# Four of 32 convolution steps summed on TensorE instead of VectorE

## The diff under test

Steps k = 0, 3, 6 and 9 get no `reduce`. TensorE sums their `Z` with eight accumulating products with the identity into the bank `pg`, and ScalarE copies the bank into `oT`. The order of the calls on each engine is part of the change.

```diff
+PE_SUMS = (0, 3, 6, 9)
+        def summed(k):
+            return sum(i < k for i in PE_SUMS)
+        def z_free(eng, k):
+            if k in PE_SUMS:
+                eng.wait_ge(s["z_used"], summed(k + 1))
+            else:
+                eng.wait_ge(s["o_ready"], k + 1 - summed(k + 1))
+        def o_complete(eng, g):
+            eng.wait_ge(s["o_ready"], NP_ * (g + 1) - summed(NP_ * (g + 1)))
+            eng.wait_ge(s["o_copied"], summed(NP_ * (g + 1)))
...
+            def o_copy(k):                                  # ScalarE
+                if k not in PE_SUMS:
+                    return
+                g, p = k // NP_, k % NP_
+                act_e.wait_ge(s["z_used"], summed(k + 1))
+                act_e.activation(oT[:, g % 2, :, 2 * HD * p:2 * HD * (p + 1)].rearrange("l e (a j) -> l a e j", a=2),
+                                 pg[:, 0:P].rearrange("l (a e j) -> l a e j", a=2, j=HD), ACT.Copy).then_inc(s["o_copied"], 1)
...
             for b in range(GB):
+                o_copy(b)
                 k_evac(1, b)
                 q_evac(1, b)
...
             q_sums(2)
+            o_copy(4)
             q_squares(2)
+            o_copy(5)
             act_e.wait_ge(s["sw_in"], 64)
...
             q_coef(2)
             query(2, 0)
+            o_copy(6)
             for g in range(1, G):
                 t = g - 1
...
+                    o_copy(NP_ * g + p - 1)
                     if p == 2:
                         token_rows(t)
...
                 if k >= 2:                                  # VectorE, mult
-                    dve.wait_ge(s["o_ready"], k - 1)
+                    z_free(dve, k - 2)
...
                 k = NP_ * g + p                             # VectorE, reduce
+                if k in PE_SUMS:
+                    return
...
+            def z_sum(k):                                   # TensorE
+                if k not in PE_SUMS:
+                    return
+                pe.wait_ge(s["y_used"], k + 1)
+                if summed(k):
+                    pe.wait_ge(s["o_copied"], summed(k))
+                z = Z[:, k % 2].rearrange("l e j i -> l (e j) i")
+                for i in range(HD):
+                    ins = pe.matmul(pg[:, 0:P], ident[:], z[:, :, i], start=(i == 0), stop=(i == HD - 1))
+                ins.then_inc(s["z_used"], 1)
...
             def out_tr(t, half):
-                pe.wait_ge(s["o_ready"], NP_ * t + NP_)
+                o_complete(pe, t)
...
             for p in range(NP_):
                 conv(0, p)
+                if p >= 2:
+                    z_sum(p - 2)
                 if 2 <= p < 6:
                     k_tr(1, p - 2)
                     q_tr(1, p - 2)
             conv(1, 0)
+            z_sum(NP_ - 2)
             for g in range(1, G):
...
                         conv(g + 1, 0)
+                    z_sum(NP_ * g + p - 1)
                     if p == 0:
                         out_tr(t, 0)
```

More of the change, by code:

```diff
@@ L213, in flamingo_block @@
             stats_ready rq_ready nbq_ready q_ready q_first k_tr q_tr k_evac q_evac kv_ready conv_done y_used o_ready
-            oT_done x1_half x1_ready powed nb_ready coef_ready act_own xn_ready base_ready xn_tr xnT_f xnT_high xnT_low
+            oT_done z_used o_copied x1_half x1_ready powed nb_ready coef_ready act_own xn_ready base_ready xn_tr xnT_f xnT_high xnT_low
             lg_done lg_ready nmx_ready topk_ready taken_done shifted exp_done m_ready rank_done rank_used dst_ready rows_ready
@@ L310, in _ @@
             sp.wait_ge(s["conv_done"], NP_ * G)
-            sp.wait_ge(s["o_ready"], NP_ * G)
+            o_complete(sp, G - 1)
             sp.wait_ge(s["oT_done"], 2 * G)
@@ L1093, in gate @@
                 if j == 0:
+                    pe.wait_ge(s["o_copied"], len(PE_SUMS))
                     pe.wait_ge(s["w_low"], 2)
```

## The computation

```python
kv = jnp.einsum('bhil,bhjl->bijhl', k_, v_)           # head_dim 8: products of channels i and j
y = jnp.fft.irfft(rfft(kv) * rfft(ssm_kernel))[..., :L]   # causal convolution along l, per head h
out = y + kv * D
out = jnp.einsum('bijhl,bhil->bjhl', out, q_)         # multiply by q and sum over the eight i
x = x + tanh(g_xattn) * out                           # q is layernorm(x); k and v are the context
x = x + tanh(g_ffn) * ffn(layernorm(x))               # ffn: 32 experts, top 4, and a shared expert
```

## Where the time went without the edit

| what | before |
|---|---|
| time, median of 3 runs | 310.7 us |
| span of the profiled execution | 306.9 us |
| VectorE busy | 203.7 us (66%) |
| TensorE matmuls busy | 271.6 us (88%) |
| ScalarE busy | 123.2 us (40%) |
| GpSimd busy | 192.3 us (63%) |
| L805, the reduce, x32 | 38.6 us, 1210 ns each |

### Its profile

How to read it: one execution, slowest core, us unless ns; L and a number is a source line. 1 busy time by engine, 2 the same in 40 slices (tenths; PEclk the granted TensorE clock), 3 DMA queues, 4 the chain that set the end, 5 groups by cost and what they waited for, 6 DMA issues and landing times.

```text
span 306.9 us, 5018 instructions
## 1 busy us (share of the span) xinstructions
PE 271.6 (88%) x1492; PEld 222.7 (73%) x1492; DVE 203.7 (66%) x586; ACT 123.2 (40%) x344; POOL 192.3 (63%) x265
## 2 busy tenths in 40 slices
PE   3977749979989989899699898899999999999990
PEld 3867739968877878787578676777777777778760
DVE  3599999896699989679927321144444444555785
ACT  2447626864749000666046700343333333321100
POOL 2897995928889785882777676026666665664200
PEclk9999997999999999999799999999999999999997
DMA  4997999999721120110299600529999999669799
GB/s 153 303 324 216 308 247 288 340 347 322 269 80 40 41 94 20 68 50 34 58 286 304 179 4 0 154 79 235 264 255 244 268 296 276 110 92 270 185 354 315
DMA packets 53322, 59.65 MB, mean 194 GB/s; under 512 B 6744, under 2 KB 48920, under 8 KB 53296
## 3 DMA queue, kind: packets, MB, share of 16 engines
q1 hardware_dynamic: 42304, 47.24, 50.7%
q0 software_dynamic: 7680, 8.95, 14.9%
q10 hardware_dynamic: 3312, 3.15, 3.0%
HBM read 36.83 MB, written 27.21 MB: 209 GB/s over the span
## 4 chain that ended last, share of the span: by engine, by line
PE 43%; DVE 27%; DMA 9%; issue 8%; ACT 7%; POOL 3%; SPq 1%; DVEq 0%; ACTq 0%; POOLq 0%
PE Y L1247 12%; DVE arena L805 7%; PE pg L1088 5%; PE pd L1266 4%; PE Y L1266 4%; DMA expert_sum<-arena,ide 4%; PE pu L1088 3%; DVE x_sb L1006 3%; PE Y L1238 2%; DVE arena L790 2%; DVE arena L795 2%; PE pm L1257 2%; DVE arena L797 2%; PE pg L1121 2%; PE pu L1121 2%
## 5 line engine op out<-in xcount | busy, mean ns | idle before, releaser
L400 POOL DMA_INDIRECT dispatched<-rows,dsu x64 | 63.4, 990 | 26.4 <-issue 18.7
L476 POOL DMA_INDIRECT expert_sum<-arena,ide x32 | 49.9, 1560 | 46.2 <-DVE arena L996 34.0
L805 DVE TENSOR_REDUCE arena<-arena 128x128 f32<-128x1024 f32 x32 | 38.6, 1210 | 0.2
L1076 PE MATMUL Y<-arena 128*128 128x144 f32 x128 | 27.6, 297 | 11.8 <-DVE arena L797 11.5
L983 DVE TENSOR_TENSOR arena<-arena,Y 128x176 f32<-128x176 f32 x32 | 10.8, 338 | 37.5 <-ACT arena L705 37.5
L1076 PEld LDWEIGHTS Y<-arena 128*128 128x128 f32 x128 | 20.2, 191 | 16.2 <-issue 14.1
L698 ACT ACTIVATE arena<-Y,wn 128x128 f32<-128x128 f32 x64 | 20.0, 363 | 29.6 <-PE Y L1238 29.5
L557 ACT ACTIVATE silu<-pg 128x512 f32<-128x512 f32 x20 | 11.9, 595 | 48.7 <-PE pg L1088 48.7
L815 DVE TENSOR_TENSOR act<-silu,pu 128x512 f32<-128x512 f32 x20 | 13.7, 685 | 24.4 <-PE pu L1088 16.4
L1078 PE MATMUL Y<-arena 128*128 128x144 f32 x128 | 26.4, 289 | 0.0
L1077 PE MATMUL Y<-arena 128*128 128x144 f32 x128 | 26.3, 288 | 0.0
(11 more groups left out here) (186 smaller groups left out, 657.3 us busy)
## 6 DMA issues: line engine op xcount, KB each, us to landing
expert_sum<-zrow SPq DMA_DIRECT2D x3, 2176.0 KB, 15.7
dispatched<-zrow SPq DMA_DIRECT2D x1, 4624.0 KB, 21.6
arena<-dispatched SPq DMA_DIRECT2D x32, 144.5 KB, 4.0
arena<-expert_sum SPq DMA_DIRECT2D x16, 256.0 KB, 5.8
arena<-in_L_ffn_w_gate_dram SPq DMA_DIRECT2D x18, 176.0 KB, 4.4
arena<-in_L_ffn_w_up_dram SPq DMA_DIRECT2D x18, 176.0 KB, 4.9
arena<-in_L_ffn_w_down_dram SPq DMA_DIRECT2D x18, 176.0 KB
first_slots<-in_L_ffn_w_gate_dram SPq DMA_DIRECT2D x14, 176.0 KB, 4.4
```

What stands on the lines that cost most here:

```text
L400: pool.indirect_dma_start(buf, bass.IndirectOffsetOnAxis(ap=dsu[:, t % 2, j:j + 1], axis=0), rows[:, t % 2, j // K, :], None, bounds_check ...
L476: pool.indirect_dma_start(accs[a], bass.IndirectOffsetOnAxis(ap=ide[:, e % NO:e % NO + 1], axis=0), ye[:, e % NO, :], None, compute_op=ALU ...
L805: dve.tensor_reduce(oT[:, g % 2, :, 2 * HD * p:2 * HD * (p + 1)].rearrange("l e (a j) -> l a e j", a=2), Z[:, p % 2].rearrange("l (a e) j ...
L1076: pe.matmul(yv[:, 0], TT[:, h, P:L], kvv[:, 0], start=True, stop=True)
```

## On the chip

Run time went up by 2.0%.

The changed kernel takes 317.26 us (315.68 to 317.95) where the kernel before takes 310.70. Over the runs of both the ratio is 1.0198, with a 95% interval of 1.0157 to 1.0239. The forecast was 309.7 us. The profiled execution has a span of 315.8 us and took 317.55 us itself.

A forecast was written before the change was run, and what follows sets the result against it. VectorE was taken to bound the early convolution steps; 0.3 us from the token rows plus 0.7 us from the clock made about 1 us, carried by TensorE to 309.7 us, 8 times in 10 between 308.5 and 311.3.

The forecast's parts named there:

- VectorE bounds the early steps: Early convolution steps: VectorE busy 12.46 of 13 us; four reduces of 1.21 us removed give at most 4.8 us.
- A sum of eight takes 1.7 us: TensorE's sum behind conv(k + 2): 0.22 us per 128-column product, estimated from 0.24 us for a 144-column convolution product.
- mult(5), that is `mult` of step 5, comes 0.2 us earlier, mult(8) 1.1 us: VectorE's early steps: with mult(k + 2) waiting for the sum, mult(5) starts 0.2 us earlier and mult(8) about 1.1 us.
- GpSimd runs about 1.2 us late and the copy of step 6 holds back the transposes of oT: Step 3's sum delays group 1's last transposes and GpSimd by about 1.2 us; step 6's copy loses the 1.1 us again.
- The missing reduce of step 9 brings mult(10) forward by 1.0 us, and the token rows gain 0.3 us: Before the token rows: mult(10) 1.0 us earlier, but GpSimd's second power ends at 46.6 us, leaving some 0.3 us gain.
- The sum of step 9 fills TensorE's gap, and the clock stays up: TensorE's 3.81 us idle before 46.49: partly filled; if the clock stays up, eight transposes end another 0.7 us earlier.
- TensorE carries the difference to the end: Stage after the eight transposes: TensorE is full there and carries the gain of about 1 us to the end.
- A slower outcome by 1 us: Strongest way to slower: clock drops anyway, late GpSimd and step 6's copy hold token rows back about 1 us; 311.7 us.

The follow-up runs named there:

- the short sum: Changed kernel with each product of the sum reading 128 adjacent columns instead of columns 32 bytes apart: 311.24 us beside 310.58 for the kernel before, 1.0025 times.

## Afterwards

### Why the prediction was wrong

The main cause of the slowdown is the length of a sum on TensorE. Its products read 128 columns that lie 32 bytes apart, and read so a float32 product takes twice its time: the sixteen instructions of a sum last 3.89 us. With 128 adjacent columns, all else equal (the kernel then adds up other columns than the reference's), they last 1.95 us, and the kernel takes 311.24 us instead of 317.26, against 310.70 before the change. Six of the 6.6 us hang on that.

- *VectorE bounds the early steps, and four reduces, 4.8 us, are the most that the change can give.* This held as a bound, and the bound was far off. With one of the eight products left in each sum, which takes most of TensorE's price away, the kernel gained 1.9 us (308.70 against 310.58 of the kernel before on the same chip). There VectorE began `mult` of step 8 2.5 us earlier (33.15 us against 35.61), but its work behind the transposes of `oT`, which waited for the copy of step 6, only 1.4 us earlier (35.59 against 37.00). That such a wait would take about 1.1 us back, the prediction did say.
- *A sum of eight takes 1.7 us, worked out from a convolution product of 144 columns at 0.24 us.* This is the step that failed. The convolution product reads runs of 36 adjacent elements; the sum reads single elements 32 bytes apart. The length was scaled by the number of columns and the way they are read was left out. Measured: 3.89 us as changed, 1.95 us with adjacent columns (about 1.8 us until the next product can start, sixteen times 0.11).
- *mult(5), that is `mult` of step 5, comes 0.2 us earlier, mult(8) 1.1 us.* They came 4.1 us (30.68 against 26.54) and 5.1 us later. The wait itself had been seen rightly: mult(k + 2) needs the buffer that the sum of step k frees, and the sum stands behind conv(k + 2). VectorE waited for the first three sums 3.75, 2.98 and 1.68 us, and three reduces less saved only 3.6. With the short sum mult(5) was 0.2 us late and mult(8) 0.6 us early, so even then a little less than forecast.
- *GpSimd runs about 1.2 us late and the copy of step 6 holds back the transposes of oT.* With the short sum both appeared: GpSimd's power for the token rows ended at 46.87 us (46.6 forecast), and the transposes waited for the copy and began at 36.78 us, where they had begun at 35.76. In the changed kernel the same route cost more: GpSimd waited 7.04 us for ScalarE's copy of the last transposes, which stood behind the sum of step 3. Its power then waited only 0.18 us for VectorE, so the two routes ended almost together. With the sums moved behind the transposes GpSimd began 2.5 us earlier, VectorE's waits grew by 1.7 us, and the kernel took 316.63 us, so GpSimd's route did not set the time by itself. The sum of step 9 held up ScalarE as well: it waited 5.53 us for transposes behind that sum, and so the token rows began only at 53.16 us, though the power had ended at 50.88.
- *The missing reduce of step 9 brings mult(10) forward by 1.0 us, and the token rows gain 0.3 us.* This term failed even with the short sum. mult(10) began at 45.06 us against 44.88, and the rows at 47.28 against 46.58. The rows wait for the power, and a power that ends at 46.6 us, as forecast, already lies behind the 46.58 at which the rows had begun, so by the prediction's own numbers they could not gain. For mult(10), the traces show that VectorE's last instruction for the token variances, which with the short sum stands right ahead of it, took 1.25 us there and 0.16 before, and that it ended with a run of GpSimd's products (45.15 and 45.12 us); why is not shown.
- *The sum of step 9 fills TensorE's gap, and the clock stays up.* This came true with the short sum: the gap of 3.81 us shrank to 1.77, and the granted clock was 1.00 between 45 and 55 us where it had been 0.77 and 0.89, partly at the lower of its two levels. With one product in each sum the gap was 3.08 us and the clock 0.73 between 45 and 50 us. From the start of the token rows to the second copy out of the eight transposes it took 3.60 us instead of 4.62, 1.0 us less where 0.7 was forecast. As the rows began 0.7 us late, that copy began at 50.88 us against 51.20: 0.3 us earlier in place of the forecast 1.0. In the changed kernel the clock stayed up there too, but it fell in another place, to 0.69 between 74.5 and 80 us, and six gate products took 2.27 us instead of 1.38.
- *TensorE carries the difference to the end.* The loss was carried: 5.45 us at GpSimd's power for the third queries (71.83 against 66.38), 6.6 us at the end between the medians. The chain of waits from there on runs through VectorE, GpSimd and ScalarE as well as TensorE, so that TensorE alone carries it is not shown. In the profiled execution, the stretch at the lower clock behind that mark widened the loss to 7.0 us; an execution with the columns 16 bytes apart reached the same mark at 71.82 us, kept a clock of 1.00, and was 1.6 us ahead at the same reduce (100.58 us against 102.21).

So the length of the sum was mis-sized, and it decided the sign. The gain of the token rows failed beside it and took most of what the clock gave: with about the length that was assumed, the kernel does not gain the forecast 1 us, but takes 1.0025 times the time before, with an interval of 0.9999 to 1.0052. A slower outcome by 1 us was named, but for other reasons, a clock that drops all the same and token rows held back by GpSimd and the copy, and not by a sum twice as long.

What stays open is whether the kernel with the short sum is slower at all: at 66 us of its trace it was 0.3 us ahead of the kernel before, and its median of 311.24 us is 0.7 us behind, which the interval just includes as no change.

### What to carry to other kernels

Before you move a reduction to TensorE, look at how its moving operand lies in memory, and take the price from a row that reads in the same way, not only from one of the same size. For float32, have the producer write it so that the columns of one product are adjacent, or at most 8 bytes apart; what that costs the producer, no run here shows. And where a producer with two buffers waits for the sum, compare the sum's whole length and its place in the queue with the time that the buffer's old reader took. Here the reduce took 1.21 us: with a sum of 0.62 us the kernel gained 1.9 us, with 1.95 us no gain could be measured, and with 3.89 us it lost 6.6. In the last case VectorE waited 8.4 us for TensorE, more than the 4.8 us of reduces that it was spared.

### What the hardware showed that was not expected

TensorE's float32 product of 128 columns came every 0.11 us per instruction with columns 4 bytes apart and with 8 bytes (a sum of sixteen instructions in 1.95 and 1.98 us), and every 0.23 us with 16 and with 32 bytes (3.82 and 3.89 us). Over these four steps the price jumps once, between 8 and 16 bytes, and does not grow from 16 to 32. The Trainium skill, page "SBUF — State Buffer", section "Door 1: The DMA port swizzle", says that SBUF has lines of 16 bytes and that at least two accesses in a row have to hit a line for full rate. The trace agrees with that rule: at 8 bytes two columns share a line, at 16 only one does. The same passage gives four fp32 elements as the step that is free; here the step of four elements took 3.82 us, so for this operand a step of two was free and one of four was not.
